# Four attention and expert layers: stacks loaded in one transfer each, a new order of transfers and steps, expert numbers loaded one by one

## What was changed

It has these parts:

- The HBM scratch of the parts now holds all six rows of pairs in stack order. A store is three transfers (some parts are written to several rows), twice the bytes of before; a load of a stack is one transfer over `6 * d` partitions in place of six over `d` partitions each. The columns of the query and key weights are permuted on the host, outside the timed kernel, so that channel `i` of all heads is contiguous.
- The unused rows of the stacks, which SyncE filled from a zero tile with four transfers, are cleared by four GpSimd memsets; the constant "own" rows come in 4 transfers in place of 16, later in the order.
- SyncE's order in f0, f1 and f2 is another, `rows_in("f1", 1)` now standing ahead of the constant rows, the key stacks being stored and loaded earlier.
- Keys of a2 and a3 are made at step 11 of the mixture (16 and 20 before); combining the first half, its norm, the turn and the queries of the next stage come one to three steps earlier. The keys of a3 go to another tile.
- The run-time expert numbers, which TensorE and VectorE read seven at a time, are read one by one.

```diff
-PAIRS = ((0, 0), (0, 1), (1, 0), (1, 1), (0, 2), (2, 0))
+PAIRS = ((0, 0), (0, 1), (0, 2), (1, 0), (1, 1), (2, 0))
+RUNS = (((0, 3, 0), (3, 2, 1), (5, 1, 2)), ((0, 3, None), (3, 2, None), (5, 1, 0)))
-SECOND_HALF = {"a0": 1, "a2": 12, "a3": 12}
+SECOND_HALF = {"a0": 1, "a2": 13, "a3": 13}
...
-        KEYS_STEP = {"f1": 16, "f2": 20}
+        KEYS_STEP = {"f1": 11, "f2": 11}
...
-                sp.dma_start(scratch[side, :, :, cols], parts[:, :, cols]).then_inc(sem("st.w"), 16)
+                for first, n, part in RUNS[side]:
+                    src = parts[:, 0:n, cols] if part is None else parts[:, part:part + 1, cols].broadcast_to([128, n, cols.stop - cols.start])
+                    sp.dma_start(scratch[side, first:first + n, :, cols].rearrange("r p t -> p r t"), src).then_inc(sem("st.w"), 16)
...
-                src = scratch[side].rearrange("(h i) c t -> i h c t", i=d)
-                for r in pairs:
-                    pair = PAIRS[r]
-                    sp.dma_start(dst[r * d:(r + 1) * d, 0:H, cols], src[:, :, pair[side], cols])\
-                      .then_inc(sem("st.k" if side else f"st.q{half}"), 16)
+                src = scratch[side].rearrange("r (i h) t -> (r i) h t", h=H)
+                sp.dma_start(dst[0:len(PAIRS) * d, 0:H, cols], src[:, :, cols]).then_inc(sem("st.k" if side else f"st.q{half}"), 16)
...
             def own_in():
-                for h in range(16):
-                    src = own_dram[:, 128 * (h % 4):128 * (h % 4 + 1)].unsqueeze(1).broadcast_to([12, TOK // 128, 128])
-                    sp.dma_start(Ks[MAX_ROW:MAX_ROW + 12, h, :].rearrange("p (k c) -> p k c", c=128), src).then_inc(sem("ld.own"), 16)
-            def rest_of_stacks():
-                sp.wait_ge(sem("a1.pv"), UNITS)
-                for i in range(4):
-                    ...
+                sp.wait_ge(sem("st.own"), 16 * 8)
+                sp.wait_ge(sem("c.zero"), 1)
+                for j in range(4):
+                    sp.dma_start(Ks[MAX_ROW:MAX_ROW + 12, j:16:4, :], own_dram[:, j:j + 1, :].broadcast_to([12, 4, TOK])).then_inc(sem("ld.own"), 16)
...
             rows_in("f1", 0)
-            rest_of_stacks()
-            y_out("f1", 0, 0)
-            y_out("f1", 0, 1)
-            own_in()
-            y_out("f1", 0, 2)
+            for q in range(3):
+                y_out("f1", 0, q)
+            stack_out("a2", 1)
             rows_in("f1", 1)
             y_out("f1", 0, 3)
+            own_in()
+            stack_in("a2", 1)
             y_out("f1", 1, 0)
-            stack_out("a2", 1)
             y_out("f1", 1, 1)
-            stack_in("a2", 1)
...
+            rows_in("f2", 1)
             y_out("f2", 0, 2)
-            rows_in("f2", 1)
+            stack_out("a3", 1)
             y_out("f2", 0, 3)
+            stack_in("a3", 1)
             y_out("f2", 1, 0)
-            stack_out("a3", 1)
             y_out("f2", 1, 1)
-            stack_in("a3", 1)
...
+                if name == "f1b.1":
+                    pool.wait_ge(sem("a1.pv"), UNITS)
+                    for i in range(2):
+                        pool.memset(big[:, 4096 * i:4096 * (i + 1)], 0.0)
+                if name == "f1c.1":
+                    for i in range(2, 4):
+                        ins = pool.memset(big[:, 4096 * i:4096 * (i + 1)], 0.0)
+                    ins.then_inc(sem("c.zero"), 1)
...
-                    if s == nb + (9 if TOPK[key] == 1 else 11):
+                    if s == nb + (9 if key in NEXT else 8):
                         combine(key, 0)
-                    if s == nb + 12 and nxt:
+                    if s == nb + (10 if key in NEXT else 9) and nxt:
                         norm_apply(nxt, 0, x, xn)
-                    if s == nb + 15 and nxt in NARROW:
+                    if s == nb + 13 and nxt in NARROW:
                         query_parts(nxt, 0)
...
-                    if s == nb + 13 and nxt in NARROW:
+                    if s == nb + 11 and nxt in NARROW:
                         turn_norm(nxt, 0)
+                    if s == nb + 12 and nxt in NARROW:
                         queries(nxt, 0)
...
-                        chosen[hf] = [pe.value_load(plan[hf][0:1, i:i + 1], min_val=0, max_val=E - 1) for i in range(MORE[key])]
+                if not SHARED[key]:
+                    for j in range(MORE[key]):
+                        load_expert(0, j)
...
+                        if kind == "more" and (hf, j) not in chosen:
+                            load_expert(hf, j)
```

More of the change, by code:

```diff
@@ L246, in build @@
         zrow = sb("zrow", [128, 2 * D])
-        own_dram = nc.dram_tensor("own_scratch", [12, 512], bf16, kind="Internal").ap()
+        own_dram = nc.dram_tensor("own_scratch", [12, 4, TOK], bf16, kind="Internal").ap()
         idx = sb("idx", [128, 2, NT], i32)
@@ L277, in got, with keys_of @@
             return {"f0": big[:, 8192:10240], "f1": late[:, 4096:6144]}.get(key, QKT)
+        def keys_of(key):
+            return late[:, 6144:7168] if key == "a3" else KT
         def gathered(key, hf):
@@ L288, in build @@
         bands = nc.dram_tensor("bands_scratch", [NT, 128, H1, BAND], fp32, kind="Internal").ap()
-        scratch = nc.dram_tensor("parts_scratch", [2, 128, 3, TOK], bf16, kind="Internal").ap()
+        scratch = nc.dram_tensor("parts_scratch", [2, len(PAIRS), 128, TOK], bf16, kind="Internal").ap()
         bank = [ctx.enter_context(nc.psum_tensor(f"bank{i}", [128, 512], fp32)) for i in range(8)]
@@ L355, in stack_out, with stack_in @@
                     sp.wait_ge(*at(key, "qp", half + 1))
-                sp.dma_start(scratch[side, :, :, cols], parts[:, :, cols]).then_inc(sem("st.w"), 16)
-            def stack_in(key, side, half=None, pairs=range(len(PAIRS))):
+                for first, n, part in RUNS[side]:
+                    src = parts[:, 0:n, cols] if part is None else parts[:, part:part + 1, cols].broadcast_to([128, n, cols.stop - cols.start])
+                    sp.dma_start(scratch[side, first:first + n, :, cols].rearrange("r p t -> p r t"), src).then_inc(sem("st.w"), 16)
+            def stack_in(key, side, half=None):
                 H, d, _ = NARROW[key]
@@ L362, in stack_in @@
                 dst = (Qs, Ks)[side]
-                sp.wait_ge(sem("st.w"), 16 * (3 * LAYER_OF[key] + (1 if side else 2 + half)))
-                src = scratch[side].rearrange("(h i) c t -> i h c t", i=d)
-                for r in pairs:
-                    pair = PAIRS[r]
-                    sp.dma_start(dst[r * d:(r + 1) * d, 0:H, cols], src[:, :, pair[side], cols])\
-                      .then_inc(sem("st.k" if side else f"st.q{half}"), 16)
+                sp.wait_ge(sem("st.w"), 48 * (3 * LAYER_OF[key] + (1 if side else 2 + half)))
+                src = scratch[side].rearrange("r (i h) t -> (r i) h t", h=H)
+                sp.dma_start(dst[0:len(PAIRS) * d, 0:H, cols], src[:, :, cols]).then_inc(sem("st.k" if side else f"st.q{half}"), 16)
             def stack(key, side, half=None):
@@ L407, in _ @@
             stack("a0", 0, 1)
-            sp.dma_start(own_dram, own[0:12, :, :].rearrange("p h k -> p (h k)")).then_inc(sem("st.own"), 16)
             sp.wait_ge(sem("c.zrow"), 1)
@@ L469, in y_out @@
                   .then_inc(stored(key, hf, q)[0], 16)
+            wide_in()
+            for i in range(8):
+                sp.dma_start(own_dram[:, :, 128 * i:128 * (i + 1)], own[0:12, :, :]).then_inc(sem("st.own"), 16)
             rows_in("f0", 0)
-            wide_in()
+            band_zeros()
             y_out("f0", 0, 0)
-            y_out("f0", 0, 1)
             rows_in("f0", 1)
[L476 to L480, removed]
+            for q in range(1, 4):
+                y_out("f0", 0, q)
+            y_out("f0", 1, 0)
+            y_out("f0", 1, 1)
             band_out(0)
-            y_out("f0", 1, 3)
             band_out(1)
+            y_out("f0", 1, 2)
             band_in(0)
             band_in(1)
+            y_out("f0", 1, 3)
             sp.wait_ge(*at("f0", "bd", 2 * all_blocks["f0"]))
@@ L515, in attention_transfers @@
                     if g == 4:
-                        stack_in(key, 0, 1, range(2))
-                    if g == 5:
-                        stack_in(key, 0, 1, range(2, 6))
+                        stack_in(key, 0, 1)
                     if 7 <= g < 15:
@@ L664, in _ @@
                 layer_norm_rstd(name)
+                if name == "f1b.1":
[6 more added lines that the diff above has]
+                    ins.then_inc(sem("c.zero"), 1)
+                    pool.wait_ge(sem("c.zero"), 1)
                 if name == "a0.0":
@@ L730, in query_parts @@
             def query_parts(key, hf):
-                dve.wait_ge(sem("st.w"), 16 * (3 * LAYER_OF[key] + 1))
+                dve.wait_ge(sem("st.w"), 48 * (3 * LAYER_OF[key] + 1))
                 dve.wait_ge(*at(key, "qt", hf + 1))
@@ L783, in keys_parts @@
                         if n:
-                            dve.wait_ge(sem("st.w"), 16 * 3 * n)
```

(56 more changed lines are left out.)

4 lines of the change are left out of this document (removed).

## The program it belongs to

```python
x = x + _L0_xattn_ref(_layernorm(x), ctx_1024, _lenS2, ...)      # "a0"
x = x + _L0_ffn_ref(_layernorm(x), ...)                          # "f0"
x = x + _L1_xattn_ref(_layernorm(x), ctx_1024, ctx_1024, ...)    # "a1"
x = x + _L1_ffn_ref(_layernorm(x), ...)                          # "f1", has an inner layer before its router
x = x + _L2_xattn_ref(_layernorm(x), ctx_1024, ctx_1024, ...)    # "a2"
x = x + _L2_ffn_ref(_layernorm(x), ...)                          # "f2"
x = x + _L3_xattn_ref(_layernorm(x), ctx_1024, ctx_1024, ...)    # "a3"
x = x + _L3_ffn_ref(_layernorm(x), ...)                          # "f3"

# a2 (a0 and a3 have the same shape of work)
query = (q @ w_q.T).reshape(B, S, H, D_K).transpose(0, 2, 1, 3)
key_ = (k @ w_k.T).reshape(B, S, H, D_K).transpose(0, 2, 1, 3)
scores = jnp.einsum('bhqd,bhkd->bhqk', query, key_) / sqrt(D_K)
attn = jax.nn.softmax(jnp.where(mask == 0, NEG, scores), axis=-1)
out = jnp.einsum('bhqk,bhkd->bhqd', attn, value)

# f2 (a mixture)
g = jax.nn.softmax(h @ Wr, axis=-1)
top2_w, top2_idx = jax.lax.top_k(g, 2)
hid = jax.nn.relu(jnp.einsum('bsh,ehf->bsef', h, W1))
expert_out = jnp.einsum('bsef,efh->bseh', hid, W2)
```

## The kernel as it stood

| | before |
|---|---|
| median of 3 runs | 949.51 us (948.25 to 954.36) |
| profiled execution, its time / its span | 954.39 us / 952.6 us |
| TensorE matmul busy | 662.8 us (70%) |
| VectorE busy | 420.8 us (44%) |
| ScalarE busy | 349.5 us (37%) |
| GpSimd busy | 198.9 us (21%) |
| main DMA queue | 82.56 MB, 35.7% of 16 engines |
| mean granted TensorE clock | 0.835 of full speed |

### Profiler output for the unedited kernel

One profiled execution on the slowest core, in us unless ns is written; L12 is line 12 of the kernel. 1 busy time (PEld: TensorE's weight loads), 2 busy tenths in 40 slices (PEclk: granted clock), 3 DMA queues, 4 the chain that ended last, 5 costly groups with the idle time before them and its releaser, 6 DMA issues. The chain is left out here.

```text
span 952.6 us, 14321 instructions
## 1 busy us (share of the span) xinstructions
PE 662.8 (70%) x4792; PEld 506.1 (53%) x4792; DVE 420.8 (44%) x1404; ACT 349.5 (37%) x914; POOL 198.9 (21%) x355
## 2 busy tenths in 40 slices
PE   3158667898759998584684457998787246697792
PEld 2025457886536666484683234766777213354791
DVE  6455624243226578743123354672315146575301
ACT  1014433455225544342342023653222113455451
POOL 8111133030003010403120221122312031122211
PEclk8558968999879999888697678998889656898986
DMA  3729041166078762263335303333123520342111
GB/s 112 119 47 305 37 154 35 54 131 111 24 174 232 241 204 75 74 137 102 82 97 84 40 17 54 95 97 78 45 70 92 92 41 25 65 153 69 53 43 52
DMA packets 97442, 90.81 MB, mean 95 GB/s; under 512 B 12232, under 2 KB 88021, under 8 KB 97372
## 3 DMA queue, kind: packets, MB, share of 16 engines
q1 hardware_dynamic: 93788, 82.56, 35.7%
q0 software_dynamic: 3584, 7.35, 2.6%
HBM read 53.06 MB, written 30.78 MB: 88 GB/s over the span
## 5 line engine op out<-in xcount | busy, mean ns | idle before, releaser
L1601 PE MATMUL bank<-big 128*128 128x256 bf16 x320 | 75.4, 313 | 111.9 <-DMA big<-parts_scratch 84.0
L1829 PE MATMUL bank<-W,spare 128*128 128x128 f32 (+1 forms) x960 | 137.9, 291 | 17.8 <-issue 15.7
L1829 PEld LDWEIGHTS bank<-W,spare 128*128 128x128 f32 x960 | 127.4, 207 | 20.1 <-issue 20.0
L861 DVE TENSOR_REDUCE negmax<-bank 128x2 f32<-128x512 f32 x128 | 85.4, 689 | 116.9 <-PE bank L1601 80.5
L1601 PEld LDWEIGHTS bank<-big 128*128 128x128 bf16 x320 | 28.6, 106 | 144.1 <-issue 81.7
L1340 ACT ACTIVATE late<-bank 128x512 f32<-128x512 f32 x120 | 70.7, 594 | 87.9 <-PE bank L1641 43.1
L1418 ACT ACTIVATE spare<-bank,W 128x128 f32<-128x128 f32 x224 | 63.8, 368 | 56.3 <-PE bank L1811 56.3
L1636 PE MATMUL bank<-big 128*128 128x256 bf16 x320 | 77.7, 294 | 2.2 <-ACT late L1340 1.2
L618 POOL DMA_INDIRECT rows_sorted<-xn,idx x56 | 55.4, 990 | 112.6 <-DVE idx L938 98.0
L1462 ACT ACTIVATE big<-big,r 128x256 f32<-128x256 f32 x64 | 32.0, 500 | 64.1 <-DVE r L1172 62.4
L650 POOL CAST nmp<-negmax 128x8 bf16<-128x8 f32 x40 | 7.7, 193 | 215.1 <-DVE negmax L861 117.0
(11 more groups left out here) (272 smaller groups left out, 1407.1 us busy)
## 6 DMA issues: line engine op xcount, KB each, us to landing
W<-in_f_wx SPq DMA_DIRECT2D x25, 578.0 KB, 7.1
late<-bands_scratch SPq DMA_DIRECT2D x8, 1024.0 KB, 5.6
big<-parts_scratch SPq DMA_DIRECT2D x18, 256.0 KB
big<-parts_scratch SPq DMA_DIRECT2D x36, 128.0 KB
W<-in_f_wx SPq DMA_DIRECT2D x8, 514.0 KB, 3.5
bands_scratch<-zrow SPq DMA_DIRECT2D x4, 768.0 KB
stage<-rows_sorted SPq DMA_DIRECT2D x11, 256.0 KB, 4.0
rows_sorted<-stage SPq DMA_DIRECT2D x11, 256.0 KB, 2.6
```

The costliest lines, as they stand in the source:

```text
L861: ins = v.tensor_reduce(negmax[:, g % 2, :, j], bank[i % 2][:, :].rearrange("p (t k) -> p t k", t=2), AX.X, ALU.max, negate=True)
L1601: ins = mm(o, Qs[:, h, S * b + 128 * t:S * b + 128 * (t + 1)], Ks[:, h, S * b:S * (b + 1)], start=True, stop=not mask)
L1829: ins = mm(dst[:, 128 * place_:128 * (place_ + 1)], hidB[n % 3][:, c, :], w2[:, 128 * c:128 * (c + 1)], start=c == 0, stop=c == FC - 1)
```

## A guess before measuring

TensorE was busy 70% of the span, its largest idle item the scores' 84.0 us wait for stacks. Gains 38 + 8 + 12 + 5 less 14 made 49 us, to about 900 us, 8 times in 10 within 880 to 923.

## Timing with the edit

Change in run time: -9.7%.

| | before | after |
|---|---|---|
| median | 951.86 us (10 runs, 948.25 to 960.67) | 860.45 us (10 runs, 858.83 to 863.09) |
| ratio, 95% interval | | 0.9029 (0.9000 to 0.9058) |
| span of the profiled execution | 952.6 us | 854.0 us |
| TensorE matmul busy, 4792 matmuls | 662.8 us | 633.3 us |
| mean granted TensorE clock | 0.835 | 0.873 |

The kernel became 9.7% faster. That of the kernel before took 954.4 us and that of the kernel after 855.7, so their spans differ by 98.6 us where the medians differ by 91.4.

What follows compares the result with a forecast made beforehand.

Steps and rivals of the forecast that it cites:

- the two long waits fall to 4 us each, 38 us; the second halves of a2 and a3 give 8; a0 loses 4: Scores' waits for stacks: single loads cut two waits (20, 26 us), gaining 38, second halves 8; a0's doubled store costs 4.
- expert numbers read singly hide 5 of 15.7 us: Before the down products: reading expert numbers one by one hides perhaps 5 us of TensorE's 15.7 us of issue.
- the rows of f1 come earlier, 12 us: In f1: moving zero and constant rows off SyncE's path cuts the 17.5 us wait to about 5, 12 gained.
- 10 us lost to waits that surface: In the mixtures: earlier combining makes VectorE wait for fetched rows, and waits behind removed ones surface, 10 us lost.
- the forecast's 49 us: Whole kernel: net gain summed from stack waits, f1's rows and expert reads, less 14 us of losses.

## Afterwards

### Why the forecast had the direction right and the size wrong

**The main cause of the gain is how the stacks are written into SBUF.** The old kernel loaded each stack in six transfers, each to 8 neighbouring partitions (16 in a0); the new one writes 48 (96) partitions in one. The new loads and their layout alone, put into the old kernel, took it from 953.1 to 907.5 us. Six transfers, put back into the changed kernel, took it from 860.5 to 928.9 us. It is neither the number of transfers nor how many partitions each covers: with eight transfers over all partitions the kernel took 847.2 us, and with six transfers of 8 partitions that lie six apart 862.7 us. In the idle stretch of a2's load the neighbouring partitions took 57 to 80 GB/s, the spread ones 154 to 159 GB/s, at a DMA engine share of about 0.6 in both. The kernels with six transfers over neighbouring and over spread partitions (928.9 and 862.7 us) differ in nothing but the partitions that a transfer writes, so what limits such a load is on that side. The Trainium skill, page "SBUF — State Buffer", section "Door 1: The DMA port swizzle", says that DMA bandwidth depends on how many of 16 SBUF ports the partitions reach, with four neighbouring partitions on one port; these runs agree. The Trainium skill, page "DMA: Bandwidth & Descriptors", section on why a DMA increments its semaphore by 16 and not by 1, says that a slowest dimension of 8 gives 8 engines. No run here shows how many engines worked: the share in this view also goes above 1 (1.14 in a part of the changed kernel's load), so 0.6 does not count them. It is not what made the load slow, since the spread transfers have the same 8.

**The slow load cost twice.** It also held up the store and so the issue of the next load. From the store of the half stack to the issue of its load it took 9.5, 8.2 and 12.9 us in a0, a2 and a3 of the old kernel, and 6.3, 3.7 and 3.7 us in the changed one; from the issue to the first scores 8.2, 15.5 and 14.4 us, and then 6.0, 9.0 and 9.0. The forecast put the first part down to the key stack that stood ahead in a3, and to its new place in the order. Either is enough. The old kernel with the new loads alone kept that order and still came to 6.2, 3.7 and 4.5 us. The changed kernel with six loads put back came to 12.1 us in a0, where the slow key stack stands just ahead, and to 3.7 us in a2 and a3, where it was loaded long before.

**Step "the two long waits fall to 4 us each, 38 us; the second halves of a2 and a3 give 8; a0 loses 4".** The mechanism (few partitions to a transfer) was near the truth: few neighbouring ones. Its total, 42 us, is close to the 44 us that the loads gave alone, and also to the 44.3 us by which all waits for stacks fell, but by luck, for each of the three parts was wrong. TensorE's wait before a2 fell from 20.6 to 11.3 us and before a3 from 25.8 to 11.6 us, 23.6 us in all and not 38: the load still takes some 9 us from its issue to the first scores, and nothing covers it. The waits for the second halves of a2 and a3, 12.8 us, went altogether. I had also read the old load of a3 as almost 20 us, up to the first maxima; up to the first scores it was 14.4. a0 did not lose 4 us: its two waits for stacks fell by 8.0 us (20.8 to 15.4, and 4.0 to 1.5), and the stretch up to the turn in f0 became 9.0 us shorter (7.1 in the old kernel with the new loads). With slow loads the doubled store did cost what I thought (first scores at 54.5 us in the old kernel, 58.0 us with the doubled store and six loads), but I had taken a0's own loads for fast already, since they were faster than a3's; with one load the scores start at 49.1 us. That was the error: a fast case was used as the floor, though it had the same fault to a lesser degree.

**The step that failed most: f0 and a1, put at almost nothing. They became 33.5 us shorter, of the 98.6 us between the two profiled spans.** The forecast gave this stretch nothing but a share of 5 us for the expert reads, though the change moves transfers there: the weights and the position table of a1 (the attention with relative positions) are issued ahead of f0's sorted rows and not behind them, VectorE uses the positions at step 6 of the mixture and not at step 2, and a1's band rows (its position scores, sent to HBM and read back shifted) go out ahead of the last two result stores of f0. The waits stood in the old trace. VectorE waited 11.05 us for the position table, whose transfer SyncE issued at 135 us and the changed kernel at 82 us, and TensorE stood 6.8 us behind it. In a1 TensorE, with its first scores out, waited 11.2 us for VectorE, which itself waited for the band rows to come back:

```profile
281.73 0.42 DVE L1172 CUSTOM_DVE_ANT_0 big<-bank,late 128x256 f32<-128x256 f32 x1 [13.46 <-DMA late<-bands_scratch]
```

They had been sent out from 259.9 us on (219.1 in the changed kernel, where VectorE waits 0.9 us), behind result stores for which SyncE was still waiting. With f0's old order of transfers and the old step of the positions put back, the changed kernel took 877.9 us, 18 us more. I had read the table of TensorE's waits only for the lines that the stack and row transfers touch, and had passed over a wait for VectorE whose own cause was a transfer in the diff.

**Step "expert numbers read singly hide 5 of 15.7 us".** With the numbers read seven at a time again, the changed kernel took 870.0 us in place of 860.5; by the ratios 8 us. The issue stops, 15.7 us before the down products and 4.9 before the up products, all went; 8.5 us came in their place before turned rows, most of it (7.1 us) at the start of f2, where the seven early reads stand on the path themselves; with the reads put back those stops were gone.

**Step "the rows of f1 come earlier, 12 us".** The wait for the second half's rows fell from 17.5 to 10.6 us, 6.9 us. Of that, 6.2 us were lost again just ahead: the wait for the norm grew from 3.1 to 9.2 us, because the GpSimd memsets that replaced SyncE's zero transfers stopped VectorE. In these waits the term was worth about 1 us, not 12. With all four memsets moved ahead, the kernel took 853.5 us.

**Step "10 us lost to waits that surface".** Right in size: the waits for the normed rows ahead of the turns (TensorE's transposes of them) grew from 12.6 to 23.3 us, and with the old steps they were 15.1. Moving the combining and the queries to earlier steps, which I had counted as part of the gain, bought nothing in sum: with the old steps the changed kernel took 857.7 us. By the traces they may have shortened f0 and a1 (by 6.8 us) and lengthened f1, a2 and f2 (by 12.8 us), where TensorE stands at the turn before the combined rows are there (it waits 7.6 us ahead of a2 and 8.1 ahead of a3); one trace of a stretch is good to some 4 us, so these two sizes are rough.

**The form of the sum.** It added idle time only. Yet of the 98.6 us, 29.5 us are not idle time: the same 4792 matmuls were busy for 662.8 us before and 633.3 us after, at a mean granted clock of 0.835 and 0.873. Behind a long wait they run at the lower of the two levels at first. In the old kernel eight up products behind the 6.8 us wait took 2.06 us at a granted clock of 0.50, the next eight 1.44 us, and the eight after those 1.06 us (the clock was 1.00 from 153.5 us on):

```profile
148.65 2.06 PE L1811 MATMUL bank<-big,W 128*128 128x128 f32 x8
...
155.70 1.06 PE L1811 MATMUL bank<-big,W 128*128 128x128 f32 x8
```

The Trainium skill, page "TensorE: Matmul & The Clock Gate", section "Part 1: The HAM clock gate", describes a clock that goes to half when TensorE has little to do; the trace agrees (0.50 granted in the long waits for stacks, that is 1.2 of 2.4 GHz). So on the average a removed us of idle time came with 1.4 us of gain here (98.6 over the 69.1 us of idle time removed). Even with this factor the forecast's 49 us would have made only some 70 of the 91.

**What stays open.** The loads alone (44 us), f0's order (18 us) and the expert reads (8 us) make 70 of the 91 us, and the parts do not simply add up. The new loads are worth 44 us in the old kernel and 69 us in the changed one; the rest of the change is worth 23 us with slow loads and 48 us with fast ones. One reason is seen in the trace: with slow loads in the new order, the early key stack held up the result stores, and TensorE waited 22.6 us ahead of a2 for the norm in place of 7.6. In f0 and a1, the old order of f0 brings back 20.4 of the 33.5 us; the expert reads (4.4 us) and the earlier steps (6.8 us) would fill most of the rest, but both are hardly more than the 4 us by which traces of the same code differ there. In the rest of the kernel the changed kernel beats the old one with only the new loads by 5.4 us in f1, 9.4 us in a2 and f2 and 3.5 us in a3 and f3, and no run assigns these to one edit; the earlier key stacks and SyncE's new order in f1 and f2 were not tried by themselves.

### What to carry to other kernels

When a transfer fills only a few SBUF partitions, look at its GB/s in a stretch in which nothing else moves, and spread the rows over partitions that lie apart or take more partitions into one transfer, before counting transfers or bytes. Do not take the fastest load of the same kind for the floor. Follow every wait of the bottleneck engine one step back to what its releaser was itself waiting for: two of the long waits here (6.8 and 11.2 us) read as VectorE's and were late transfers. Add to the idle time that a change removes the slow matmuls behind it, and take as lost the part of a wait that only moves to the next data on the same path.

### What the runs showed of the hardware that was not expected

In these traces VectorE's `tensor_scalar` on fp32 in SBUF stood still while a GpSimd memset ran. Four of them on 128x128 took 1.11 us without a memset beside them. In the changed kernel they took 7.28 us beside two memsets of 3.6 us each:

```profile
379.03 7.28 DVE L729 TENSOR_SCALAR xn<-xm,mv,rstd 128x128 f32<-128x128 f32 x4 [0.52 <-POOL rstd L586]
379.06 7.11 POOL L664 MEMSET big<- 128x4096 f32 x2
```

With four memsets in a row the group took 10.73 us, about the length of three of them, as if it went on only between memsets; `tensor_tensor` operations beside the last memset kept their 0.69 us. The Trainium skill, page "SBUF — State Buffer", section "Who interferes with whom", says that a `tensor_scalar` in a two-port mode and a GpSimd instruction lock each other out for the whole of one; the trace agrees in the times, and does not show the mode.

Six transfers over every sixth partition moved 154 to 159 GB/s at a DMA engine share of 0.58 to 0.62, where neighbouring ones moved 57 to 80 GB/s at 0.57 to 0.64. The share of DMA time alone did not tell a load that runs well from one that is held up. One transfer over all 48 partitions moved 118 to 126 GB/s at a share of 0.81 to 0.98, and was no slower in all (9.0 us from issue to first scores, 9.5 for the spread ones).
